# A two-layer start, a longer first gather, an earlier load and another ScalarE order in a DLRM tower kernel

## The chip, the core and the metric

The kernel runs on 1 core of one Trainium2 chip. The metric is the device time of one execution in microseconds (us). A core has five engines that run their own instruction lists and meet at semaphores: TensorE (PE in the rows; its weight loads are PEld), VectorE (DVE), ScalarE (ACT), GpSimd (POOL) and SyncE (SP), which here only issues transfers (its queue is SPq in the rows). SBUF is the on-chip memory of 128 partitions, PSUM the accumulator memory that TensorE writes.

## What is computed

2048 samples (B) each have 32 table indices. The 32 gathered rows of 16 numbers form `e` (B, 32, 16). Three compressed-interaction layers follow, each made of products of the embedding with the layer before it, summed with weights; then a small dense tower:

```python
x0 = e; xk = x0
for W in (W0, W1, W2):            # W: (32, hk_1, 64), hk_1 = 32, 64, 64
    xk = relu(einsum('bmd,bhd,mhk->bkd', x0, xk, W))
    outs.append(sum(xk, axis=2))
z = concatenate(outs, axis=1)     # (B, 192)
h = concatenate([z, dense_ctx], axis=1)
h = maximum(h @ W_top1 + b_top1, 0); h = maximum(h @ W_top2 + b_top2, 0)
y = h @ W_top3
```

Everything is float32.

## The kernel before, in words

**Tiles and steps.** A tile is 128 samples; there are 16. A step `s` is half of a tile's 16 embedding components: 32 steps, each with 1024 columns (8 components by 128 samples). For each step three layers are computed, written (layer, step) below.

**The data of a step.** GpSimd gathers the embedding rows of a tile with one indirect transfer for each table (32 a tile, 16 a step: `gather_half`) into one of two `emb` buffers. ScalarE copies a step's half into `emb4` (`copy_emb`), TensorE transposes it into PSUM (`transpose`, bank pair `tr`), and ScalarE copies that to `x0t` (`take_x0`). SyncE stores `x0t` to DRAM in five transfers (`store_rows`, lines 172 to 176), waits until they have landed, and reads it back as shifted windows: five window tiles into `rep_a` in two loads (`load_a`, groups of three and of two tiles, three buffers), three window tiles into `rep_b` (`load_b`, two buffers).

**The products and the layers.** Layer 0 multiplies `tr` with five window tiles. For layers 1 and 2 ScalarE moves the layer before from its accumulator to `x_sb` (`keep_x`, four instructions), makes a copy with the 32-partition groups swapped, `s_sb` (`keep_s`, four instructions), and puts both in PSUM, as `x_ps` (`show_x`) and `s_ps` (`show_s`); each is multiplied with the eight window tiles. VectorE makes the products in groups of one to three tiles in three `slot` buffers in turn (`product`, line 331; the group numbers count from 0 within a layer: layer 0 has 2 groups, layers 1 and 2 have 5, the first 3 from `x_ps`). GpSimd makes the rest: four tiles of layer 1 from `rep_a` and three of layer 2 from `rep_b`, each one instruction into `pool_prod` (`products`, line 291). TensorE multiplies every product tile with its weights and sums in an accumulator (`layer_of`, line 391): in layer 1 it takes GpSimd's tiles ahead of group 3, in layer 2 ahead of everything else.

**The order.** Every engine's order is written out by hand in its own loop, and must fit the table `ORDER` (line 43), by which slots and accumulators are given out. In a step TensorE and VectorE go through layer 1 of step s, layer 0 of step s+1 and layer 2 of step s-1; TensorE does the transposes for step s+2 within that layer 2, ahead of its group 1 (`TR_SLOT`). ScalarE's loop is at lines 576 to 600, GpSimd's at 305 to 309: products of (1, s+1), products of (2, s), then the 16 gathers of `gather_half(s + 5)`, which run out after s = 26. SyncE's is at 221 to 239. Half of the steps also have a reduction of layers 0 and 1 on VectorE (line 341) and a quarter one of layer 2 (line 348). After the last step comes the dense tower (lines 447 to 477 on TensorE).

In these loops an engine's waits are in order: whatever stands behind a waiting instruction waits too.

## Time and profile before

| | us |
|---|---|
| device time, median of 3 runs (lowest, highest) | 1358.09 (1350.57, 1359.32) |
| device time of the profiled execution | 1353.8 |
| its span | 1352.0 |
| busy: TensorE / VectorE / GpSimd / ScalarE | 1146.5 / 1109.0 / 985.5 / 859.4 |
| share of the span | 85% / 82% / 73% / 64% |
| mean granted TensorE clock, share of 2.4 GHz | 0.984 |

The profiled execution takes 1.8 us beside its span and lies 4.3 us below the median. A busy share is a mean over a start (to about 125 us), 28 steps that are much alike, four last steps without gathers, and the dense tower (the last 60 us, in which GpSimd and VectorE have next to nothing to do). Time in which an engine issues a transfer is not counted as busy in these shares except for the instruction itself: each gather of GpSimd shows 0.94 us busy, and the next one starts 1.25 us after it.

### The profile page before, as it was taken

Reading aid. Unit: us, or ns where it says so; the run is one execution under the profiler, and the core shown is the slowest. Engines: PE = TensorE matmul, PEld = TensorE weight load, DVE = VectorE, ACT = ScalarE, POOL = GpSimd, SP = SyncE. Lnnn points to the kernel's source line nnn. Section 1 sums busy time; section 2 is a strip of 40 time slices with the busy share of each in tenths; the row PEclk is TensorE's granted clock in tenths of the full one; section 3 lists DMA queues with packets and bytes.
Section 4 is the critical chain, followed back from the end, with each engine's and each line's share of the span. In section 5 each row is a group of like instructions: output and inputs, shape, how many; then the busy total and the mean of one; then the engine's idle time right before and its main releaser. Section 6 shows DMA issues by size and latency. Waiting matters only on the chain.

```text
span 1352.0 us, 13650 instructions
## 1 busy us (share of the span) xinstructions
PE 1146.5 (85%) x5136; PEld 405.6 (30%) x5136; DVE 1109.0 (82%) x409; ACT 859.4 (64%) x861; POOL 985.5 (73%) x582
## 2 busy tenths in 40 slices
PE   0065899998988889999988998899999888999898
PEld 0021333333333333333333333333333333333243
DVE  0155799999989998999999998899899898999810
ACT  0146666666776777766667777766666776776432
POOL 7758888888888888888888888778888886444100
PEclk9987999999999999999999999999999999999999
DMA  2333333333444443333334444433333443332000
GB/s 47 140 146 104 127 102 124 116 127 143 145 146 147 146 146 130 108 120 124 116 139 148 147 144 146 145 115 103 124 113 138 147 144 146 143 143 99 26 6 0
DMA packets 44185, 162.96 MB, mean 121 GB/s; under 512 B 14580, under 2 KB 26612, under 8 KB 31816
## 3 DMA queue, kind: packets, MB, share of 16 engines
q1 hardware_dynamic: 27736, 157.87, 31.1%
q0 software_dynamic: 16384, 4.23, 3.2%
q8 instruction: 40, 0.66, 0.2%
q14 instruction: 25, 0.20, 0.0%
HBM read 142.64 MB, written 19.41 MB: 120 GB/s over the span
## 4 chain that ended last, share of the span: by engine, by line
PE 43%; DVE 17%; issue 17%; ACT 15%; POOL 4%; DMA 2%; SPq 0%; DVEq 0%; ACTq 0%; POOLq 0%
PE acc L391 37%; DVE slot L331 16%; ACT s_sb L523 9%; POOL emb L270 3%; PE tr L385 2%; ACT x_ps L532 2%; ACT relu L547 1%; POOL pool_prod L291 1%; DMA rep_b<-rows_dram 1%; PE s_ps L468 1%; DVE z L341 1%; ACT s_ps L539 1%; PE x_ps L468 1%; PE tr L468 1%; DMA rep_a<-rows_dram 0%
## 5 line engine op out<-in xcount | busy, mean ns | idle before, releaser
L391 PE MATMUL acc<-slot,w_sb 128*64 128x512 f32 x3840 | 874.3, 603 | 148.0 <-DVE slot L331 147.9
L270 POOL DMA_INDIRECT emb<-in_tbl,ids_sb x512 | 484.5, 946 | 152.4 <-issue 148.5
L391 PEld LDWEIGHTS acc<-slot,w_sb 128*64 128x64 f32 x3840 | 285.1, 138 | 702.5 <-issue 585.6
L331 DVE TENSOR_TENSOR slot<-x_ps,rep_a 128x3072 f32<-128x3072 f32 (+1 forms) x128 | 355.1, 2816 | 65.1 <-ACT x_ps L532 64.8
L291 POOL TENSOR_TENSOR pool_prod<-s_sb,rep_a 128x4096 f32<-128x4096 f32 x32 | 285.9, 8935 | 116.5 <-ACT s_sb L523 116.4
L523 ACT ACTIVATE s_sb<-x_sb 32x1024 f32<-32x1024 f32 x256 | 270.2, 1055 | 3.9
L511 ACT ACTIVATE x_sb<-acc 64x512 f32<-64x512 f32 x256 | 151.5, 592 | 141.7 <-PE acc L391 139.2
L331 DVE TENSOR_TENSOR slot<-x_ps,rep_b 128x3072 f32<-128x3072 f32 x64 | 214.5, 3351 | 31.7 <-PE acc L391 25.6
L331 DVE TENSOR_TENSOR slot<-tr,rep_a 128x3072 f32<-128x3072 f32 x64 | 177.5, 2813 | 71.0 <-DMA rep_a<-rows_dram 64.8
L291 POOL TENSOR_TENSOR pool_prod<-s_sb,rep_b 128x3072 f32<-128x3072 f32 x32 | 216.1, 6754 | 14.4 <-ACT s_sb L523 14.4
L331 DVE TENSOR_TENSOR slot<-s_ps,rep_a 128x3072 f32<-128x3072 f32 (+2 forms) x96 | 216.4, 2281 | 7.2 <-PE acc L391 6.8
L391 PE MATMUL acc<-pool_prod,w_sb 128*64 128x512 f32 x896 | 205.5, 597 | 5.0 <-POOL pool_prod L291 5.0
L547 ACT ACTIVATE relu<-x_sb 64x1024 f32<-64x1024 f32 x64 | 128.0, 2001 | 18.5 <-DVE z L341 17.5
L539 ACT ACTIVATE s_ps<-s_sb 128x1024 f32<-128x1024 f32 x64 | 67.9, 1062 | 73.7 <-DVE slot L331 73.7
L391 PEld LDWEIGHTS acc<-pool_prod,w_sb 128*64 128x64 f32 x896 | 67.9, 138 | 132.8 <-issue 126.1
L331 DVE TENSOR_TENSOR slot<-s_ps,rep_b 128x3072 f32<-128x3072 f32 x32 | 107.1, 3348 | 0.2 <-PE acc L391 0.2
L496 ACT ACTIVATE x0t<-tr 128x1024 f32<-128x1024 f32 x32 | 32.9, 1028 | 109.6 <-PE tr L385 109.5
L487 ACT ACTIVATE emb<-emb 128x1024 f32<-128x1024 f32 x32 | 63.5, 1985 | 49.3 <-DMA emb<-in_tbl,ids_sb 48.6
L532 ACT ACTIVATE x_ps<-x_sb 128x1024 f32<-128x1024 f32 x64 | 65.9, 1029 | 32.0 <-DVE slot L331 31.2
L563 ACT ACTIVATE relu<-acc 64x512 f32<-64x512 f32 x64 | 67.2, 1049 | 21.7 <-PE acc L391 20.9
L385 PE MATMUL tr<-ident,emb 128*128 128x128 f32 x256 | 35.8, 284 | 47.0 <-ACT emb L487 47.0
L385 PEld LDWEIGHTS tr<-ident,emb 128*128 128x128 f32 x256 | 28.1, 143 | 72.2 <-issue 70.3
(37 smaller groups left out, 163.3 us busy)
## 6 DMA issues: line engine op xcount, KB each, us to landing
rep_a<-rows_dram SPq DMA_DIRECT2D x32, 1536.0 KB, 8.4
rep_b<-rows_dram SPq DMA_DIRECT2D x32, 1536.0 KB, 8.6
rep_a<-rows_dram SPq DMA_DIRECT2D x32, 1024.0 KB, 10.5
rows_dram<-x0t SPq DMA_DIRECT2D x128, 128.0 KB
emb<-in_tbl,ids_sb POOLq DMA_INDIRECT x512
w_sb<-in_W SPq DMA_DIRECT2D x2, 512.0 KB, 4.8
rows_dram<-x0t SPq DMA_DIRECT2D x32, 32.0 KB
z_dram<-z SPq DMA_DIRECT2D x16, 64.0 KB, 1.6
```

The source lines that it names most:

```text
L270: nc.gpsimd.indirect_dma_start(emb[i % 2][:, m, :], None, tables[m][:, :], bass.IndirectOffsetOnAxis(ap=ids_sb[:, i % IDS, m:m + 1], axis= ...
L291: nc.gpsimd.tensor_tensor(pool_prod[layer][:, :, :, :], s_sb[layer][:, :, :].unsqueeze(2).broadcast_to([P, 2, n, CH]), rep_tiles(s, t, n), ...
L331: nc.vector.tensor_tensor(slots[n % NSLOT][:, :, 0:width, :], x[:, :, :].unsqueeze(2).broadcast_to([P, 2, width, CH]), rep_tiles(s, t, wid ...
L385: last = nc.tensor.transpose(tr[:, c, P * d:P * (d + 1)], of, ident[:, :])
L391: last = nc.tensor.matmul(bank[H * c:H * c + H, :], weight, moving[:, c, :], start=start, stop=stop)
L487: nc.scalar.activation(emb4[:, :, :, :], emb[i % 2][:, :, d:d + D // 2].rearrange("p m d -> p d m").unsqueeze(2) .broadcast_to([P, D // 2, ...
L511: last = nc.scalar.activation(x_sb[layer][H * half:H * half + H, c, :], bank[H * c:H * c + H, :], ACT.Relu)
L523: last = nc.scalar.activation(s_sb[layer][QUAD * quad:QUAD * (quad + 1), :, :], x_sb[layer][of:of + QUAD, :, :], ACT.Copy)
L532: nc.scalar.activation(x_ps[:, :, :], x_sb[layer][:, :, :], ACT.Copy).then_inc(x_ready[layer], 1)
L539: nc.scalar.activation(s_ps[:, :, :], s_sb[layer][:, :, :], ACT.Copy).then_inc(s_ready[layer], 1)
L547: nc.scalar.activation(relu01[H * layer:H * layer + H, :, d:d + 2 * DC].rearrange("k b d -> k d b"), x_sb[layer + 1][0:H, :, :].rearrange( ...
L563: last = nc.scalar.activation(relu2[H * half:H * half + H, :, d:d + DC].rearrange("k b d -> k d b"), bank[H * c:H * c + H, :].rearrange("k ...
```

## The change

Four places are touched.

- **Layer 0 of steps 0 and 1 back to back.** `ORDER` begins with (0, 0), (0, 1); TensorE, VectorE and ScalarE follow. The transposed rows of step 1 go to the `s_ps` banks (`x0_ps`), all others to `tr` as before, so that step 1's transposes need not wait for step 0's products.
- **Gathers.** GpSimd issues all 32 gathers of the second tile ahead of its first product, where it issued 20 before and 12 after it.
- **SyncE.** In a step `load_b(s + 1)` with its waits stands ahead of `store_rows(s + 2)`, where it stood behind it.
- **ScalarE.** In the loop `keep_s(1, s + 1)` goes ahead of `take_x0(s + 2)`, where it stood behind it; the first step is written out by hand.

GpSimd's start. L270 rows are gathers, L291 rows its products; `rep_a` marks those of layer 1.

```order
 L298 AFFINE_SELECT ident<-ident 128x128
-L270 DMA emb<-in_tbl,ids_sb 128x16 x52
+L270 DMA emb<-in_tbl,ids_sb 128x16 x64
 L291 TENSOR_TENSOR pool_prod<-s_sb,rep_a 128x4096
-L270 DMA emb<-in_tbl,ids_sb 128x16 x28
+L270 DMA emb<-in_tbl,ids_sb 128x16 x16
 L291 TENSOR_TENSOR pool_prod<-s_sb,rep_a 128x4096
```

Twelve gathers have moved from behind the product of (1, 0) to ahead of it; the number ahead of the product of (1, 1) is 80 in both.

ScalarE from the transfer of layer 1's accumulator to the copy `s_ps` in the loop, before:

```order
L511 ACTIVATE x_sb<-acc 64x512 x4
L487 ACTIVATE emb<-emb 128x1024
L511 ACTIVATE x_sb<-acc 64x512 x4
L496 ACTIVATE x0t<-tr 128x1024
L523 ACTIVATE s_sb<-x_sb 32x1024 x4
L532 ACTIVATE x_ps<-x_sb 128x1024
```

and now:

```order
L510 ACTIVATE x_sb<-acc 64x512 x4
L486 ACTIVATE emb<-emb 128x1024
L510 ACTIVATE x_sb<-acc 64x512 x4
L522 ACTIVATE s_sb<-x_sb 32x1024 x4
L495 ACTIVATE x0t<-tr 128x1024
L531 ACTIVATE x_ps<-x_sb 128x1024
```

The `x0t` copy, which waits for TensorE's transposes, has gone behind the four `s_sb` copies, which do not.

SyncE in one step of its loop, before:

```order
L175 DMA rows_dram<-x0t 4x8x1024 x4
L176 DMA rows_dram<-x0t 8x1024
L189 DMA rep_b<-rows_dram 128x3072
L185 DMA rep_a<-rows_dram 128x3072
L185 DMA rep_a<-rows_dram 128x2048
```

and now:

```order
L189 DMA rep_b<-rows_dram 128x3072
L175 DMA rows_dram<-x0t 4x8x1024 x4
L176 DMA rows_dram<-x0t 8x1024
L185 DMA rep_a<-rows_dram 128x3072
L185 DMA rep_a<-rows_dram 128x2048
```

The `rep_b` load has gone from behind the five stores to ahead of them, in the same queue.

```diff
--- before.py
+++ after.py
@@ -35,15 +35,14 @@
          2: (("x", 0, 3), ("x", 3, 2), ("x", 5, 3), ("s", 0, 3), ("s", 3, 2))}
 X_SLOTS = 3
 TR_SLOT = 1
-AHEAD = 20
 IDS = 4
 F1, F2 = 512, 256
 NB = B // CH
 
-ORDER = [(0, 0)]
+ORDER = [(0, 0), (0, 1)]
 for _s in range(STEPS + 1):
     ORDER += [(1, _s)] if _s < STEPS else []
-    ORDER += [(0, _s + 1)] if _s + 1 < STEPS else []
+    ORDER += [(0, _s + 1)] if 1 <= _s < STEPS - 1 else []
     ORDER += [(2, _s - 1)] if _s >= 1 else []
 RUN = {run: n for n, run in enumerate(ORDER)}
 FIRST_SLOT = {run: sum(len(SLOTS[layer]) for layer, _ in ORDER[:n]) for n, run in enumerate(ORDER)}
@@ -111,6 +110,7 @@
         x_ps = ps("x_ps", [P, 2, CH])
         s_ps = ps("s_ps", [P, 2, CH])
         tr = ps("tr", [P, 2, CH])
+        x0_ps = [s_ps if s == 1 else tr for s in range(STEPS)]
         mlp_banks = [bank[:, c, :] for bank in (tr, x_ps, s_ps) for c in range(2)]
 
         ids_in = [sem(f"ids_in{n}") for n in range(IDS)]
@@ -223,12 +223,12 @@
                     store_z01(s // 2 - 1)
                 if s % 4 == 1 and s >= 5:
                     store_z2((s - 5) // 4)
-                if s + 2 < STEPS:
-                    store_rows(s + 2)
                 if s >= 1:
                     sp.wait_ge(slot_full, x_slots_end(2, s - 1))
                     sp.wait_ge(pool_full[2], s)
                     load_b(s + 1)
+                if s + 2 < STEPS:
+                    store_rows(s + 2)
                 if s + 2 < STEPS:
                     sp.wait_ge(rows_stored, 16 * ROWS_DMAS * (s + 3))
                     for g in range(len(A_GROUPS)):
@@ -298,9 +298,8 @@
             nc.gpsimd.affine_select(out=ident[:, :], in_=ident[:, :], compare_op=ALU.not_equal, fill=1.0,
                                     base=0, pattern=[[-1, P]], channel_multiplier=1).then_inc(ident_made, 1)
             gather(0, range(M))
-            gather(1, range(AHEAD))
+            gather(1, range(M))
             products(1, 0)
-            gather(1, range(AHEAD, M))
             gather_half(4)
             for s in range(STEPS):
                 if s + 1 < STEPS:
@@ -319,7 +318,7 @@
                 if of == "c":
                     dve.wait_ge(x0_ready, s + 1)
                     dve.wait_ge(rep_a_in[s % NA][k], 16 * (s // NA + 1))
-                    x = tr
+                    x = x0_ps[s]
                 elif of == "x":
                     if layer == 1 and t == A_TILES:
                         dve.wait_ge(rep_b_in[s % NB_], 16 * (s // NB_ + 1))
@@ -350,8 +349,9 @@
             dve.wait_ge(w0_in, 32)
             nc.vector.tensor_tensor(w0_sb[:, 1:L0_TILES - 1, :], w0_sb[:, 1:L0_TILES - 1, :],
                                     w0_swap_sb, ALU.add).then_inc(w0_summed, 1)
-            for k in range(len(SLOTS[0])):
-                product(0, 0, k)
+            for s in range(2):
+                for k in range(len(SLOTS[0])):
+                    product(0, s, k)
             for s in range(STEPS + 1):
                 if s < STEPS:
                     for k in range(X_SLOTS):
@@ -363,7 +363,7 @@
                 if s < STEPS:
                     for k in range(X_SLOTS, len(SLOTS[1])):
                         product(1, s, k)
-                if s + 1 < STEPS:
+                if 1 <= s < STEPS - 1:
                     for k in range(len(SLOTS[0])):
                         product(0, s + 1, k)
                 if s >= 1:
@@ -376,13 +376,13 @@
             def transpose(s):
 
                 pe.wait_ge(emb_copied, s + 1)
-                if s > 0:
+                if s >= 2:
                     pe.wait_ge(x0_ready, s)
-                    pe.wait_ge(slot_full, slots_end(0, s - 1))
+                    pe.wait_ge(slot_full, slots_end(0, 0 if s == 2 else s - 1))
                 for c in range(2):
                     for d in range(DC):
                         of = emb4[:, c * DC + d, :, :].rearrange("p g m -> p (g m)")
-                        last = nc.tensor.transpose(tr[:, c, P * d:P * (d + 1)], of, ident[:, :])
+                        last = nc.tensor.transpose(x0_ps[s][:, c, P * d:P * (d + 1)], of, ident[:, :])
                 last.then_inc(transposed, 1)
 
             def pair_tile(bank, weight, moving, start, stop):
@@ -430,19 +430,18 @@
 
             pe.wait_ge(ident_made, 2)
             transpose(0)
+            transpose(1)
             pe.wait_ge(w0_summed, 1)
             layer_of(0, 0)
-            transpose(1)
+            layer_of(0, 1)
             pe.wait_ge(weights_in, 16 * 5)
             for s in range(STEPS + 1):
                 if s < STEPS:
-                    layer_of(1, s)
-                if s + 1 < STEPS:
+                    layer_of(1, s, 2 if s == 0 else None)
+                if 1 <= s < STEPS - 1:
                     layer_of(0, s + 1)
                 if s >= 1:
                     layer_of(2, s - 1, s + 2 if s + 2 < STEPS else None)
-                else:
-                    transpose(2)
 
             pe.wait_ge(mlp_in, 16 * 3)
             pe.wait_ge(z_early_in, 32)
@@ -493,7 +492,7 @@
                 act.wait_ge(transposed, s + 1)
                 if s > 0:
                     act.wait_ge(rows_stored, 16 * ROWS_DMAS * s)
-                nc.scalar.activation(x0t[:, :].rearrange("p (c n) -> p c n", c=2), tr[:, :, :], ACT.Copy)\
+                nc.scalar.activation(x0t[:, :].rearrange("p (c n) -> p c n", c=2), x0_ps[s][:, :, :], ACT.Copy)\
                     .then_inc(x0_ready, 1)
 
             def keep_x(layer, s):
@@ -568,36 +567,44 @@
             copy_emb(0)
             take_x0(0)
             copy_emb(1)
+            take_x0(1)
             keep_x(1, 0)
             show_x(1, 0, None)
             keep_s(1, 0)
-            show_s(1, 0, None)
-            take_x0(1)
-            for s in range(STEPS + 1):
+            keep_relu01(0, 0)
+            show_s(1, 0, (0, 1))
+            keep_x(1, 1)
+            copy_emb(2)
+            keep_s(1, 1)
+            take_x0(2)
+            show_x(1, 1, (1, 0))
+            keep_x(2, 0)
+            keep_s(2, 0)
+            keep_relu01(1, 0)
+            show_s(1, 1, (1, 0))
+            for s in range(1, STEPS + 1):
                 if s >= 2:
                     keep_relu2(s - 2)
-                if s >= 1:
-                    show_x(2, s - 1, (1, s) if s < STEPS else (2, s - 2))
+                show_x(2, s - 1, (1, s) if s < STEPS else (2, s - 2))
                 if s < STEPS:
                     keep_relu01(0, s)
-                if s >= 1:
-                    show_s(2, s - 1, (1, s) if s < STEPS else (2, s - 2))
+                show_s(2, s - 1, (1, s) if s < STEPS else (2, s - 2))
                 if s < STEPS:
                     keep_x(2, s)
                 if s + 2 < STEPS:
                     copy_emb(s + 2)
                 if s + 1 < STEPS:
                     keep_x(1, s + 1)
+                    keep_s(1, s + 1)
                 if s + 2 < STEPS:
                     take_x0(s + 2)
                 if s + 1 < STEPS:
-                    keep_s(1, s + 1)
-                    show_x(1, s + 1, (2, s - 1) if s >= 1 else (1, s))
+                    show_x(1, s + 1, (2, s - 1))
                 if s < STEPS:
                     keep_s(2, s)
                     keep_relu01(1, s)
                 if s + 1 < STEPS:
-                    show_s(1, s + 1, (2, s - 1) if s >= 1 else (1, s))
+                    show_s(1, s + 1, (2, s - 1))
             keep_relu2(STEPS - 1)
 
             act.wait_ge(weights_in, 16 * 5)
```

## Rows read from the trace of the kernel before

**Rows 1.** The page's part 1: busy us (share of the span) and instructions of each engine

```profile
PE 1146.5 (85%) x5136; PEld 405.6 (30%) x5136; DVE 1109.0 (82%) x409; ACT 859.4 (64%) x861; POOL 985.5 (73%) x582
```

**Rows 2.** Waits: engine and line, what it waited for, us in total, times, longest

```profile
POOL pool_prod L291 <- ACT s_sb L523: 130.9, 31, 21.3
...
PE acc L391 <- POOL pool_prod L291: 5.0, 2, 4.0
```

**Rows 3.** Timeline of GpSimd, start: start us, us, engine, line, what [idle before]

```profile
66.60 0.94 POOL L270 DMA_INDIRECT emb<-in_tbl,ids_sb  x1 [0.30 <-issue]
...
80.32 8.93 POOL L291 TENSOR_TENSOR pool_prod<-s_sb,rep_a 128x4096 f32<-128x4096 f32 x1 [12.79 <-ACT s_sb L523]
89.41 0.98 POOL L270 DMA_INDIRECT emb<-in_tbl,ids_sb  x1 [0.16 <-issue]
...
124.10 8.92 POOL L291 TENSOR_TENSOR pool_prod<-s_sb,rep_a 128x4096 f32<-128x4096 f32 x1
```

**Rows 4.** Timeline of GpSimd, one step in the middle

```profile
492.57 8.93 POOL L291 TENSOR_TENSOR pool_prod<-s_sb,rep_a 128x4096 f32<-128x4096 f32 x1 [2.01 <-ACT s_sb L523]
...
529.28 8.94 POOL L291 TENSOR_TENSOR pool_prod<-s_sb,rep_a 128x4096 f32<-128x4096 f32 x1 [1.23 <-ACT s_sb L523]
```

**Rows 5.** Timeline of GpSimd, the product behind the last gather

```profile
1126.94 8.94 POOL L291 TENSOR_TENSOR pool_prod<-s_sb,rep_a 128x4096 f32<-128x4096 f32 x1 [1.36 <-ACT s_sb L523]
```

**Rows 6.** Timeline of ScalarE, the same step in the middle

```profile
487.02 1.03 ACT L496 ACTIVATE x0t<-tr 128x1024 f32<-128x1024 f32 x1 [3.77 <-PE tr L385]
488.08 4.26 ACT L523 ACTIVATE s_sb<-x_sb 32x1024 f32<-32x1024 f32 x4
492.36 1.03 ACT L532 ACTIVATE x_ps<-x_sb 128x1024 f32<-128x1024 f32 x1
```

**Rows 7.** Timeline of VectorE, the same step, and two near the end

```profile
487.00 5.54 DVE L331 TENSOR_TENSOR slot<-s_ps,rep_a 128x3072 f32<-128x3072 f32 x2
493.49 5.55 DVE L331 TENSOR_TENSOR slot<-x_ps,rep_a 128x3072 f32<-128x3072 f32 x2 [0.95 <-ACT x_ps L532]
500.16 3.36 DVE L331 TENSOR_TENSOR slot<-x_ps,rep_b 128x3072 f32<-128x3072 f32 x1 [1.12 <-PE acc L391]
...
1164.86 5.55 DVE L331 TENSOR_TENSOR slot<-x_ps,rep_a 128x3072 f32<-128x3072 f32 x2 [0.94 <-ACT x_ps L532]
...
1201.80 5.56 DVE L331 TENSOR_TENSOR slot<-x_ps,rep_a 128x3072 f32<-128x3072 f32 x2 [0.94 <-ACT x_ps L532]
```

**Rows 8.** Timeline of TensorE, the same step (two matmul records for each float32 matmul)

```profile
506.20 3.60 PE L391 MATMUL acc<-pool_prod,w_sb 128*64 128x512 f32 x16
...
523.63 8.80 PE L391 MATMUL acc<-slot,w_sb 128*64 128x512 f32 x40
```

**Rows 9.** Timeline of SyncE's queue, the same step

```profile
488.14 2.49 SPq L175 DMA_DIRECT2D rows_dram<-x0t  x4
...
491.26 0.33 SPq L189 DMA_DIRECT2D rep_b<-rows_dram  x1
496.47 0.80 SPq L185 DMA_DIRECT2D rep_a<-rows_dram  x2
```

**Rows 10.** The page's part 6: issues, KB each, median us from issue to landing

```profile
rep_a<-rows_dram SPq DMA_DIRECT2D x32, 1536.0 KB, 8.4
rep_b<-rows_dram SPq DMA_DIRECT2D x32, 1536.0 KB, 8.6
```

**Rows 11.** The same view of 40 to 125 us alone

```profile
rep_a<-rows_dram SPq DMA_DIRECT2D x3, 1536.0 KB, 6.0
```

**Rows 12.** Two stretches: us, busy of PE, PEld, DVE, ACT, POOL, then the granted clock

```profile
530.00:604.00 74.00, 67.42 (x316) 24.11 (x314) 70.33 (x27) 52.64 (x54) 61.79 (x37) 1.00 0.38 135
...
826.00:900.00 74.00, 66.58 (x299) 22.43 (x296) 68.82 (x26) 49.09 (x50) 60.74 (x36) 0.95 0.38 131
```

**Rows 13.** Timeline of the start: SyncE's first loads, VectorE's wait for the second ones

```profile
56.77 0.82 SPq L185 DMA_DIRECT2D rep_a<-rows_dram  x2
...
96.78 5.55 DVE L331 TENSOR_TENSOR slot<-tr,rep_a 128x3072 f32<-128x3072 f32 x2 [7.63 <-DMA rep_a<-rows_dram]
```

## The prediction, written before the changed kernel was timed

> **What bounds the kernel now.** I read the busy shares first [rows 1], then the waits [rows 2], then the timelines of one step in the middle [rows 4, 6 to 9], and last those of the start [rows 3, 13]. The shares name no bound: VectorE and TensorE stand at 82% and 85%. GpSimd's 73% misleads most. After each gather, busy 0.94 us, it issues the next 1.24 us after the last one's start: the 28 gathers between 89.41 and 124.10 take 34.69 us [rows 3]. Its own step shows this better: from one product of layer 1 to the next are 36.71 us, of which it waits 1.23 [rows 4]. So it has work for **35.48 us** of each step, while a step takes (1126.94 - 124.10) / 27 = **37.14 us** on average [rows 3, 5]. It waits for ScalarE's `s_sb` 130.9 us in all [rows 2]. TensorE waits for its products only twice, 5.0 us [rows 2]: at present GpSimd is never late, only close to it.
>
> What makes 37.14 is a circle through ScalarE and the transfers. ScalarE ends layer 1's `x_sb`, sits idle 3.77 us for the transposes, copies `x0t` at 487.02, then `s_sb` (4.26) and `x_ps` [rows 6], and VectorE waits 0.95 us for `x_ps` at 493.49 [rows 7]. Then it waits 1.12 us more ahead of the `rep_b` product. The row names PE, which had long been done; the load of `rep_b`, issued at 491.26 [rows 9] and landing 8.6 later [rows 10] at 499.9, fits the start at 500.16 to 0.3 us. Both waits stand in nearly every step.
>
> **ScalarE's order.** `s_sb` goes into the idle 3.77 us: it starts at 483.28 and ends at 487.54, `x0t` follows 0.52 later than before, ending at 488.57, and `x_ps` is ready at 489.6, 3.8 us earlier than at 493.39. VectorE's five products ahead of it end at 492.54 (487.00 + 5.54), so its 0.95 us are gone. What is late next is `x0t` by 0.5 us, for the stores. GpSimd's input comes 4.8 us earlier, which ends its waits of 1 to 2 us a step.
>
> **The load of `rep_b`.** It waits for the third `x_ps` product of layer 2, done at 487.0, so it is issued there and not at 491.26, 4.2 us earlier; its 1.12 us of wait go too. The cost falls on the stores behind it. I bound their delay from below by nothing and from above by the whole 8.6 us in which the load lands. I take a small value: with nothing ahead of it a load of this size lands in 6.0 us [rows 11], so at 493.1, and the stores' own issue goes on until about 491.7. They now land 8.3 us after the first one's issue (488.14 to 496.47); I put the new landing at 498. The `rep_a` load then finds no `rep_b` in front and lands in 6.0 rather than 8.4 [rows 10, 11]: at 504, where before it was 504.9. The two effects cancel.
>
> **What VectorE and TensorE could then do.** VectorE's busy time is 1109.0 / 32 = 34.7 us a step [rows 1]. TensorE runs 76 matmul records (16 + 36 + 12 + 12) and eight short transposes (1.0 us) in the 17.43 us from 506.20 to 523.63 [rows 8], 0.216 us a record. A step has 30 + 7 product tiles with four records each, 148, so it needs 148 x 0.216 + 1.0 = 33.0 us. Both are below GpSimd's 35.48. So the saved 2.1 us a step cannot all be kept: **GpSimd becomes the bound**, at 35.5 us a step, and 1.66 us a step are kept. I check that the circle closes with its product as zero: TensorE takes it at 8.95 and reaches the end of layer 2's third group 17.43 + 20 x 0.216 = 21.7 later, at 30.7. That frees the slot in which VectorE's next layer 1 begins (three slots, so never more than three groups ahead). Its groups end at 34.0, 36.2 and 39.5 (5.54 us for two, 3.3 for the third [rows 7]); TensorE is through the third at 42.2 and waits 2.2 us for GpSimd's next product, which comes at 35.5 + 8.95 = 44.4. In that same step the transposes end at 26.7, `s_sb` for the next product at 27.2, 8 us before GpSimd can start, and `x0t` at 28.2. With 15.5 us for stores and load (above: 504 - 488.6) `rep_a` is there at 43.7. TensorE wants layer 0's first group 32 records behind the product, at 51.3, so VectorE must begin it by 47.9: the nearest margin, 4 us.
>
> **The start.** The 12 gathers move into the 12.79 us in which GpSimd waited at 80.32 [rows 3]. The 64th gather ends at 66.60 + 12 x 1.24 + 0.94 = 82.4, so the first product starts 2.1 us later than now. Then come 9.1 us (80.32 to 89.41) and 16 gathers, 19.8: the product of (1, 1) starts at **111.3** instead of 124.10, 12.8 earlier. Its input must be there. Layer 0 of step 1 needs the second `rep_a`. Its stores cannot be issued before the first loads (56.77 [rows 13]) let `x0t` go, and then lie behind 4 MB of loads, so I put it at 80 (before: 96.78 [rows 13]). Layer 0 of step 1 is then through TensorE at about 87, `s_sb` ready at 96: 15 us to spare. What is paid is VectorE's first layer 1, which begins near 85 instead of 76, and about 7 us in which it waits for the first `s_ps`, whose copy now stands behind layer 2's `s_sb`. Both are covered by GpSimd, whose next products reach TensorE at 120 and 156 when it is ready at about 111 and 154. Without that cover they would cost up to 9 + 7 us once.
>
> **The sum.** From 111.3, 27 steps of 35.48 give 1069.3 for the product that now starts at 1126.94 [rows 5]: 57.6 us gained. No gathers are left then. VectorE begins the next layer 1 30.7 later instead of 37.92 (1164.86 [rows 7]): 7.2. The step after is VectorE's own 35.0 (36.94 between the two rows, less both waits): 1.9. The last layers and the tower are not changed, with 0.7 us in the one step left. The total is 67.4. I take off 1.4 for a last step without a reduction, in which VectorE must wait for slots: **66 us**. 1353.8 - 66 = 1287.8 us. The median of the runs shown is 4.3 above the profiled execution. Some of it is TensorE's clock, which in one stretch had a mean of 0.95 between its levels of 1.2 and 2.4 GHz where it was 1.00 elsewhere [rows 12]. A bound on GpSimd hides such a dip up to 8 us, so I leave the forecast at **1288**, against the median of 1358.1.
>
> **Rivals.**
> 1. *The stores wait behind `rep_b`.* This one comes out slower. A circle runs from `x0t` through stores and `rep_a` to layer 0 and back: a step lasts at least 15.8 + D (28.2 less 12.4, which is 47.9 one step earlier), D from `x0t` to `rep_a`. Now D is 504.9 - 488.05 = 16.9; I expect 15.5. It decides above 19.7. If the stores moved only after `rep_b` had landed (495.7) and then took all of their 8.3 us, `rep_a` would be there at 512.4: D = 24, a step of 40, so 27 x 2.9 = 78 us more than now, less the 21 gained at both ends, 1411. Slower than before it is above D = 22. For it: all go through one queue, and a `rep_a` load behind a `rep_b` takes 8.4 rather than 6.0. Against it: D has the room worked out above. 4%. The Trainium skill says, in "DMA: Bandwidth & Descriptors", section "Two DMAs through the same engine are not ordered", that descriptors of one queue start in order but are pipelined. By that rule the stores would indeed begin behind the load, yet behind its reads alone, and the forecast would stand.
> 2. *Another circle holds the step above 35.5*, for instance a `x_ps` or slot wait that I count 1 us too short, or TensorE's clock. TensorE needs 33.3 of 35.5 us from product to product; where the mean clock is 0.95 that becomes 35.1, and only below does it bind. At 36.0 to 36.5 a step the time is 1302 to 1315. 12%.
> 3. *The steady steps keep their 37.14* because a wait only moves. Then the start's 12.8 us are left, 1341. 6%.
> 4. *VectorE, now denser, slows GpSimd's instructions.* Against it: a product lasts 8.93 at 80.32, where VectorE has just begun, and 8.93 or 8.94 among busy steps [rows 3 to 5]. 2%, with rival 2's prices.
> 5. *The start stalls as much as it gains and the rest gains nothing*: within 1%. 4%.
>
> **Numbers.** The forecast has 72%, with its own range of 1280 to 1297: three us for the start, four for the tail, three for the mean of 27 steps. Within 1%, about what a measurement of this kernel can tell from no change, is 1344.5 to 1371.7. Faster by more: the forecast and rivals 2, 3 and 4, 92%; same 4%; slower 4%. The range of 8 in 10 takes in the forecast's own and most of rival 2: 1279 to 1312.
>
> **What would show it.** GpSimd's products of layer 1 should start 35.5 us apart with hardly an idle time before them up to the 28th, the second at 111 and the 28th at 1069; its waits for ScalarE should shrink from 130.9 to 50 to 75 us, all behind the last gather. TensorE should wait for `pool_prod` in nearly every step, 1 to 2 us, 10 at the first. VectorE's waits for `x_ps` and ahead of the `rep_b` product should be gone or hidden. SyncE should issue `rep_b` ahead of the stores and `rep_a` within 11 us of `x0t`. The prediction is wrong if a product of GpSimd waits for `s_sb` in the middle, or if VectorE waits for `rep_a` there.

## The result

| | before | changed |
|---|---|---|
| device time, median of the runs | 1357.17 us (4 runs, 1350.57 to 1359.32) | 1288.27 us (4 runs, 1288.21 to 1288.96) |
| ratio, 95% interval | | 0.9501 [0.9468, 0.9535] |
| span of the profiled execution | 1352.0 us | 1287.2 us |
| busy TensorE / VectorE / GpSimd / ScalarE | 1146.5 / 1109.0 / 985.5 / 859.4 | 1135.4 / 1106.8 / 987.1 / 859.1 |
| mean granted TensorE clock | 0.984 | 0.993 |

The changed kernel is 5.0% faster. The same work is done in busy times that are nearly the same; 64.8 us of idle time are gone from the span.

### The profile after

First GpSimd's waits and those for it, in the view of waits of the changed kernel (engine and line, what it waited for, us in total, times, longest). These answer to [rows 2].

```profile
PEld acc L391 <- POOL pool_prod L291: 77.8, 28, 6.0
...
POOL pool_prod L291 <- ACT s_sb L522: 63.7, 4, 19.3
...
PE acc L391 <- POOL pool_prod L291: 53.1, 28, 5.1
...
DVE slot L330 <- ACT x_ps L531: 3.9, 1, 3.9
```

GpSimd's waits for ScalarE have fallen from 130.9 us in 31 times to 63.7 in 4, and TensorE's for GpSimd have risen from 2 times to 28. The roles are exchanged. The timeline of GpSimd shows the same; its rows answer to [rows 3 to 5].

```profile
82.43 8.92 POOL L291 TENSOR_TENSOR pool_prod<-s_sb,rep_a 128x4096 f32<-128x4096 f32 x1
111.25 8.89 POOL L291 TENSOR_TENSOR pool_prod<-s_sb,rep_a 128x4096 f32<-128x4096 f32 x1
...
146.72 8.95 POOL L291 TENSOR_TENSOR pool_prod<-s_sb,rep_a 128x4096 f32<-128x4096 f32 x1
...
1036.05 8.96 POOL L291 TENSOR_TENSOR pool_prod<-s_sb,rep_a 128x4096 f32<-128x4096 f32 x1
...
1071.63 8.97 POOL L291 TENSOR_TENSOR pool_prod<-s_sb,rep_a 128x4096 f32<-128x4096 f32 x1
...
1099.14 8.97 POOL L291 TENSOR_TENSOR pool_prod<-s_sb,rep_a 128x4096 f32<-128x4096 f32 x1 [11.84 <-ACT s_sb L522]
```

No product has a wait in brackets until the gathers have run out. The second of layer 1 starts at 111.25 and the 28th at 1071.63: 27 steps of 35.57 us. Where the 64.8 us came from can be read at three points: 124.10 has become 111.25 (12.9 us), 1126.94 has become 1071.63 (55.3 us, so 42.4 between them), and 9.5 us came behind that.

One step in the middle, TensorE, of the changed kernel (start us, us, engine, line, what, idle time before it and what ended it). It answers to [rows 8].

```profile
506.80 2.79 PE L391 MATMUL acc<-slot,w_sb 128*64 128x512 f32 x12 [0.34 <-DVE slot L330]
511.44 3.65 PE L391 MATMUL acc<-pool_prod,w_sb 128*64 128x512 f32 x16 [1.85 <-POOL pool_prod L291]
```

and of the same step ScalarE and SyncE's queue:

```profile
489.89 4.25 ACT L522 ACTIVATE s_sb<-x_sb 32x1024 f32<-32x1024 f32 x4
494.16 1.03 ACT L495 ACTIVATE x0t<-tr 128x1024 f32<-128x1024 f32 x1
495.22 1.03 ACT L531 ACTIVATE x_ps<-x_sb 128x1024 f32<-128x1024 f32 x1
```

```profile
491.86 0.32 SPq L189 DMA_DIRECT2D rep_b<-rows_dram  x1
495.29 3.04 SPq L175 DMA_DIRECT2D rows_dram<-x0t  x4
498.37 0.83 SPq L176 DMA_DIRECT2D rows_dram<-x0t  x1
503.66 0.80 SPq L185 DMA_DIRECT2D rep_a<-rows_dram  x2
```

ScalarE has no idle time in front of `x0t` now, where [rows 6] showed 3.77 us. The load of `rep_b` goes 3.4 us ahead of the first store. From that store to the end of the wait behind the stores are 8.37 us, against 8.33 in [rows 9]. This step is a short one and that of [rows 9] a long one, so the two do not show what the load ahead costs: from 200 to 1090 us the same distance is 7.62 us in the median before (24 steps, 7.43 to 8.47) and 8.67 now (25 steps, 8.16 to 9.63). The stores take about 1.05 us longer behind the load. Part 6 of the page, the last number being the median us from issue to landing, shows both loads landing faster now that they are no longer under way together:

```profile
rep_a<-rows_dram SPq DMA_DIRECT2D x32, 1536.0 KB, 5.7
rep_b<-rows_dram SPq DMA_DIRECT2D x32, 1536.0 KB, 6.0
```

They were 8.4 and 8.6 [rows 10].

### The profile page after: what moved, and what is told of

Its sections match the earlier page's. It is cut to its first block, busy times and chain, and to the rows that moved or that the text cites. A ratio compares the mean times of both kernels' runs of the same rounds, so it can differ in the third digit from the quotient of the medians.

```text
span 1287.2 us, 13650 instructions
## 1 busy us (share of the span) xinstructions
PE 1135.4 (88%) x5136; PEld 388.8 (30%) x5136; DVE 1106.8 (86%) x409; ACT 859.1 (67%) x861; POOL 987.1 (77%) x582
## 4 chain that ended last, share of the span: by engine, by line
POOL 31%; PE 26%; ACT 24%; issue 12%; DMA 3%; DVE 2%; SPq 1%; ACTq 0%; DVEq 0%; POOLq 0%
PE acc L391 21%; POOL pool_prod L291 19%; POOL emb L270 12%; ACT x_sb L510 9%; ACT s_sb L522 6%; ACT emb L486 4%; ACT x0t L495 2%; DMA rows_dram<-x0t 2%; ACT x_ps L531 2%; DVE slot L330 2%; PE s_ps L467 1%; DMA rep_a<-rows_dram 1%; SPq L175 1%; PE x_ps L467 1%; PE tr L467 1%
## 5 line engine op out<-in xcount | busy, mean ns | idle before, releaser
L391 PE MATMUL acc<-slot,w_sb 128*64 128x512 f32 x3840 | 856.5, 598 | 42.4 <-DVE slot L330 42.2
L270 POOL DMA_INDIRECT emb<-in_tbl,ids_sb x512 | 485.2, 948 | 152.8 <-issue 151.0
L391 PEld LDWEIGHTS acc<-slot,w_sb 128*64 128x64 f32 x3840 | 272.9, 138 | 593.3 <-issue 530.2
L291 POOL TENSOR_TENSOR pool_prod<-s_sb,rep_a 128x4096 f32<-128x4096 f32 x32 | 286.5, 8952 | 49.7 <-ACT s_sb L522 49.3
L330 DVE TENSOR_TENSOR slot<-s_ps,rep_a 128x3072 f32<-128x3072 f32 (+2 forms) x98 | 222.2, 2295 | 35.8 <-PE acc L391 16.4
L330 DVE TENSOR_TENSOR slot<-tr,rep_a 128x3072 f32<-128x3072 f32 (+1 forms) x62 | 172.7, 2816 | 67.9 <-DMA rep_a<-rows_dram 56.9
L291 POOL TENSOR_TENSOR pool_prod<-s_sb,rep_b 128x3072 f32<-128x3072 f32 x32 | 216.5, 6765 | 14.4 <-ACT s_sb L522 14.4
L546 ACT ACTIVATE relu<-x_sb 64x1024 f32<-64x1024 f32 x64 | 127.2, 1987 | 18.5 <-DVE z L340 17.5
L391 PEld LDWEIGHTS acc<-pool_prod,w_sb 128*64 128x64 f32 x896 | 62.6, 138 | 190.6 <-issue 112.8
L340 DVE TENSOR_REDUCE z<-relu 128x128 f32<-128x2048 f32 x16 | 36.4, 2276 | 0.0
```

Of the source, the lines that this page charges most:

```text
L270: nc.gpsimd.indirect_dma_start(emb[i % 2][:, m, :], None, tables[m][:, :], bass.IndirectOffsetOnAxis(ap=ids_sb[:, i % IDS, m:m + 1], axis= ...
L291: nc.gpsimd.tensor_tensor(pool_prod[layer][:, :, :, :], s_sb[layer][:, :, :].unsqueeze(2).broadcast_to([P, 2, n, CH]), rep_tiles(s, t, n), ...
L330: nc.vector.tensor_tensor(slots[n % NSLOT][:, :, 0:width, :], x[:, :, :].unsqueeze(2).broadcast_to([P, 2, width, CH]), rep_tiles(s, t, wid ...
L391: last = nc.tensor.matmul(bank[H * c:H * c + H, :], weight, moving[:, c, :], start=start, stop=stop)
L546: nc.scalar.activation(relu01[H * layer:H * layer + H, :, d:d + 2 * DC].rearrange("k b d -> k d b"), x_sb[layer + 1][0:H, :, :].rearrange( ...
```

## The experiments

The theory: the changed kernel is paced by GpSimd, from its first product on; before, it was paced by a circle (a chain of waits that comes back to its start one step later) through `x0t`, the stores, `rep_b` and `x_ps`. The rivals: the parts simply add up, or some other circle holds the step. Each run below was timed beside the kernel before on the same chip, and each ratio is against that.

### Each part of the loop alone, and both

ScalarE's order alone, in the kernel before:

```diff
                 if s + 1 < STEPS:
                     keep_x(1, s + 1)
+                    keep_s(1, s + 1)
                 if s + 2 < STEPS:
                     take_x0(s + 2)
                 if s + 1 < STEPS:
-                    keep_s(1, s + 1)
                     show_x(1, s + 1, ...)
```

> The kernel before with ScalarE's order alone changed in its loop (s_sb of layer 1 ahead of x0t). Theory (two waits in series on VectorE, the second one set by x0t, the stores and the rep_b load behind them): the 0.95 us wait for x_ps goes, but rep_b is loaded 0.5 us later, since x0t is, so the wait ahead of the rep_b product grows from about 1.1 to about 2.5 us. A step gets 0 to 0.5 us longer: 1354 to 1368 us, no gain by itself. Rival (each part keeps its own share): about 1 us a step less, 1330 us.

Measured: 1420.17 us, ratio 1.0435 [1.0385, 1.0485]. The direction was the theory's, the size was not: 61 us slower than the kernel before beside it, where the expected range ended 9 us above that. VectorE and TensorE in one of its steps, and SyncE's queue, show why:

```profile
474.45 5.54 DVE L331 TENSOR_TENSOR slot<-x_ps,rep_a 128x3072 f32<-128x3072 f32 x2
483.19 3.36 DVE L331 TENSOR_TENSOR slot<-x_ps,rep_b 128x3072 f32<-128x3072 f32 x1 [3.19 <-PE acc L391]
```

```profile
486.60 5.39 PE L391 MATMUL acc<-slot,w_sb 128*64 128x512 f32 x12 [3.70 <-DVE slot L331]
```

```profile
471.75 2.62 SPq L175 DMA_DIRECT2D rows_dram<-x0t  x4
474.41 0.50 SPq L176 DMA_DIRECT2D rows_dram<-x0t  x1
475.01 0.33 SPq L189 DMA_DIRECT2D rep_b<-rows_dram  x1
```

The wait for `x_ps` is gone, but `rep_b`, issued at 475.01, lets the product begin only at 483.19: the wait ahead of it has become 3.2 us here and 4.3 in the next step, more than the 2.5 expected. VectorE's start is earlier, the load's is not. So TensorE has one gap of 3.7 to 4.7 us where it had two. The two and the records behind them, in the kernel before:

```profile
497.00 4.51 PE L391 MATMUL acc<-slot,w_sb 128*64 128x512 f32 x20 [1.28 <-DVE slot L331]
503.57 2.79 PE L391 MATMUL acc<-slot,w_sb 128*64 128x512 f32 x12 [2.07 <-DVE slot L331]
```

Behind the one gap the 12 records take 5.39 us here, where in the kernel before they take 2.79. That is a clock of 1.2 instead of 2.4 GHz: from 486.60 to 492.00 us the granted clock is 0.50, and its mean from 200 to 1000 us is 0.93 where it was 0.99. In the 19 steps between 212 and 926 us these 12 records take 4.14 to 5.39 us, 4.88 in the mean, so the clock costs about 2.1 us a step. It can lie in the circle, since the next transposes and the next `x0t` come behind these records. The sizes fit: GpSimd's products of layer 1 come 39.29 us apart in the mean, 2.15 more than 37.14. No run kept the gap and the clock both, so this share of the clock is a reading and not shown by itself. The Trainium skill ("TensorE: Matmul & The Clock Gate", its part 1) says that the array falls to 1.2 GHz when it has been idle and comes back under sustained work; the trace agrees, with up to 5.39 against 2.79 us for the same records.

The `rep_b` load ahead of the stores alone:

```diff
+                if s >= 1:
+                    ...
+                    load_b(s + 1)
                 if s + 2 < STEPS:
                     store_rows(s + 2)
-                if s >= 1:
-                    ...
-                    load_b(s + 1)
```

> The kernel before with the rep_b load ahead of the stores in SyncE's loop, nothing else. Theory: the wait ahead of the rep_b product goes, the 0.95 us for x_ps stays: 36.0 to 36.3 us a step, 1325 to 1332 us. Rival (the stores pay for it behind the load): no gain or slower, with VectorE waiting for rep_a at the tr products.

Measured: 1318.49 us, ratio 0.969 [0.9656, 0.9725], 6.5 us better than the theory's best. The rival falls, as no wait for `rep_a` came up in the middle. VectorE, two steps:

```profile
484.26 5.55 DVE L331 TENSOR_TENSOR slot<-x_ps,rep_a 128x3072 f32<-128x3072 f32 x2 [0.95 <-ACT x_ps L532]
489.74 3.35 DVE L331 TENSOR_TENSOR slot<-x_ps,rep_b 128x3072 f32<-128x3072 f32 x1
...
519.76 5.55 DVE L331 TENSOR_TENSOR slot<-x_ps,rep_a 128x3072 f32<-128x3072 f32 x2 [1.92 <-ACT x_ps L532]
```

The wait for `rep_b` is gone and that for `x_ps` has stayed, as expected. GpSimd's products of layer 1 run from 124.81 to 1094.80 here, 35.93 us a step, a little under the 36.0 to 36.3 of the expectation.

Half of the rival is true, however: the stores do pay. SyncE's queue in one step:

```profile
441.88 0.32 SPq L189 DMA_DIRECT2D rep_b<-rows_dram  x1
442.92 2.60 SPq L175 DMA_DIRECT2D rows_dram<-x0t  x4
454.18 0.80 SPq L185 DMA_DIRECT2D rep_a<-rows_dram  x2
```

From the first store to the end of the wait are 11.26 us. In the 18 steps (from 200 to 1090 us) in which the load goes 1.0 us ahead of the first store it is 11.2 in the median, in the 6 in which it goes 2.7 ahead 8.6, and with the load behind the stores 7.6. So the delay is 3.6 us when the load is close and 1 us when it is not; nobody waits for it here, because `rep_a` has that much time to spare.

Both, with the old start:

> Both of the above in the kernel before, with the old start. Theory (GpSimd becomes the bound at 35.5 us a step, started at about 124 rather than 111): 12 to 14 us above the changed kernel, 1300 to 1303 us, more than the sum of the two single changes. Rival (no bound by GpSimd; the two gains add up to 2.1 us a step): 1285 to 1295.

Measured: 1302.32 us, ratio 0.9576 [0.9542, 0.961]. Its products start at 124.71 and 1084.76, 35.56 us a step: GpSimd's pace again, begun later. So ScalarE's order loses 61 us without the early `rep_b` and gains 16 us with it (1318.5 to 1302.3): the parts do not add up.

### The same from the other side: one part of the changed kernel undone

`rep_b` behind the stores again, all else as changed:

> The changed kernel with rep_b behind the stores again; ScalarE's new order, the start and the gathers stay. Theory (x0t later, so rep_b later, then a gap on TensorE of over 3 us behind which its clock is at 1.2 GHz, as in the run with ScalarE's order alone): the whole gain and more is lost, 1400 to 1412 us, with a mean granted clock near 0.93. Rival (the start's head start or GpSimd's pace covers it): 1290 to 1300.

Measured: 1407.03 us, ratio 1.0374 [1.0316, 1.0431], mean clock of the profiled execution 0.938. TensorE:

```profile
475.21 5.39 PE L391 MATMUL acc<-slot,w_sb 128*64 128x512 f32 x12 [4.27 <-DVE slot L330]
```

The theory holds, with the same slow 5.39 us behind a gap of 4.27. The early start still counts: this is 13.1 us less than the 1420.17 of the same loop with the old start.

ScalarE's loop in the old order, all else as changed:

> The changed kernel with x0t ahead of s_sb on ScalarE in the loop again; rep_b ahead of the stores, the start and the gathers stay. Theory: as the run with rep_b alone, less the start's 13 us: 1303 to 1307 us, VectorE waiting 0.95 to 1.9 us a step for x_ps. Rival (once rep_b is early ScalarE's order is worth nothing): 1288.

Measured: 1305.66 us, ratio 0.9622 [0.9569, 0.9675], as the theory had it: 17 us above the changed kernel.

### The start

Gathers alone, in the kernel before:

```diff
-            gather(1, range(AHEAD))
+            gather(1, range(M))
             products(1, 0)
-            gather(1, range(AHEAD, M))
```

> The kernel before with all 32 gathers of the second tile ahead of GpSimd's first product, nothing else. Theory: TensorE's 4 us wait at 133 for the second product of layer 1 and what stood behind it go, once: 5 to 12 us less, 1344 to 1352; the steps keep their 37.1. Rival (the first product, 2 us later, delays what follows): 0 to 3 us slower.

Measured: 1351.42 us (10 runs, 1341.09 to 1356.41), ratio 0.994 [0.9914, 0.9966]: 8 us less, as the theory said; the interval allows 5 to 12. GpSimd's second product starts at 112.52, and TensorE's wait at 133 is gone. Of the 11.6 us won there 8.8 are left at the 28th product (1118.18 against 1126.94).

Gathers undone in the changed kernel:

> The changed kernel with the gathers as before (20 of the second tile ahead of the first product, 12 behind it). Theory (GpSimd sets the pace from the start, so every us it idles at the start is paid in full): GpSimd idles 13 to 14 us ahead of its first product and the product of (1, 1) starts at about 125 instead of 111: 1301 to 1303 us. Rival (something else paces the start): less than 5 us lost.

Measured: 1303.38 us, ratio 0.9593 [0.9544, 0.9643], 0.4 us above the expected range. The second product starts at 124.77 and the 28th at 1084.48: 13.5 us later than 111.25 and 12.9 later than 1071.63. What GpSimd idles at the start is paid in full. This kernel differs from the one with both loop changes and the old start only in the two-layer start, and in the order of ScalarE's first step that goes with it. The two take 1303.38 and 1302.32: **layer 0 of two steps back to back is worth nothing by itself**. With the gathers moved and the loop changed that pair was not run. An estimate from the starts of GpSimd's second product, 112.52 with the gathers alone and 111.25 in the changed kernel, is 1.3 us.

The start with the old loop:

> The changed kernel with the loop's two changes undone (x0t ahead of s_sb on ScalarE, rep_b behind the stores); the two-layer start and the gathers stay. Theory: the start's gain alone, steps of 37.1: 1338 to 1343 us. Rival (the start gains nothing by itself): 1354.

Measured: 1346.64 us (10 runs, 1343.10 to 1349.60), ratio 0.991 [0.9887, 0.9933]. The rival falls. The median lies 4 us above the theory's range, but that range was counted down from 1353.8, the profiled execution of the kernel before. Beside the median on this chip, 1359.69, the gain is 13.1 us, which is all of the 12.9. In the two profiled executions the 28th products start at 1119.65 and 1126.94, only 7.3 us apart; single executions differ by 6.5 us in this kernel and by 13.5 in the one before, so this pair does not show that a part was lost.

The same comparison can be made in four loops. The medians with the old and the new start are 1359.69 and 1346.64 in the old loop, 1420.17 and 1407.03 with ScalarE's order alone, 1318.49 and 1305.66 with the early `rep_b` alone, 1302.32 and 1288.27 with both: 13.1, 13.1, 12.8 and 14.1 us. (Three of these pairs come from different chips, on which the kernel before had medians of 1357.2 to 1360.7.) So the start's gain is about the same in all four loops, whoever paces them, unlike the loop's two edits, which do not add. What is open is the share of layer 0 back to back: beside the gathers alone in the old loop, 1351.42, this run is 4.8 us faster, but the two intervals overlap.

### GpSimd's share taken away

Fewer gathers:

```diff
-                for m in ms:
+                for m in [m for m in ms if i < 2 or m % 8 != 7]:
```

with the two waits on `gathered` counted accordingly. This kernel leaves out four of the 32 gathers of each tile from the third tile on, so it computes something else; only its time is of use.

> The changed kernel without 4 of the 32 gathers of each tile from the third tile on (those tables' rows are left as they were, so this part of the input is not read anew). GpSimd's own need falls by 2 x 1.24 = 2.5 us a step, to 33.1. Theory: the bound goes over to VectorE, 34.5 to 34.9 us a step with its waits for slots: 1265 to 1273 us, and TensorE no longer waits for pool_prod. Rival (the steps are held by another circle at 35.5): no change, 1288.

Measured: 1264.29 us, ratio 0.9308 [0.9258, 0.9359], 24 us under the changed kernel, 1 us under the expected range. Its waits:

```profile
POOL pool_prod L291 <- ACT s_sb L522: 108.0, 27, 19.5
...
PE acc L391 <- DVE slot L330: 64.3, 80, 14.0
...
PE acc L391 <- POOL pool_prod L291: 2.4, 1, 2.4
```

TensorE waited for GpSimd 28 times and does so once now; GpSimd waits again. VectorE is busy 796.56 of the 800 us between 200 and 1000, where in the changed kernel it is 778.13. So the next bound is VectorE, and it stands some 24 us under the present one. The rival, another circle at 35.5, is out.

A tile moved instead of left out. GpSimd makes three of layer 1's `s` tiles and VectorE two in one group, in the steps for which `fewer` holds:

```diff
+def fewer(layer, s):
+    return layer == 1 and s % 4 == 3
+
+def pool_tiles(layer, s):
+    return (0, 3) if fewer(layer, s) else POOL_TILES[layer]
+
+def groups(layer, s):
+    return SLOTS[1][0:3] + (("s", 3, 2), SLOTS[1][4]) if fewer(layer, s) else SLOTS[layer]
```

`product` and `layer_of` then take `groups(layer, s)` for `SLOTS[layer]`, and `products` and `layer_of` take `pool_tiles(layer, s)` for `POOL_TILES[layer]`.

> The changed kernel with one of GpSimd's four layer-1 tiles given to VectorE in the steps s % 4 == 3, those in which VectorE has no reduction. GpSimd needs 2.24 us less in one step of four, 35.0 on average, VectorE 1.1 more in that step, 34.8 on average. Theory: both are nearly full, 27 x 0.5 = 12 to 15 us less: 1273 to 1277 us. Rival (VectorE's longer step costs as much as GpSimd gains): 1285 to 1290.

Measured: 1274.60 us, ratio 0.9382 [0.9334, 0.9431], as the theory said. A product of three tiles takes 6.76 to 6.79 us instead of 8.96, and TensorE waits for GpSimd 21 times, 36.5 us.

> As the run with one layer-1 tile given to VectorE in a quarter of the steps, but in every odd step. GpSimd then needs 34.4 us a step on average, VectorE 34.6 + 0.55 = 35.1 with its reductions. Theory: the bound has gone over to VectorE and it is a little worse than with a quarter: 1275 to 1282 us. Rival (GpSimd's share still decides): 1258 to 1264.

Measured: 1275.41 us, ratio 0.94 [0.9348, 0.9452], inside the theory's range. VectorE is busy 800.00 of the 800 us from 200 to 1000, and TensorE waits for GpSimd once, 0.7 us: the bound has gone over.

The condition was then `s % 8 in (1, 3, 7)`:

> One layer-1 tile given from GpSimd to VectorE in three steps of eight (s % 8 = 1, 3, 7). The run with a quarter of the steps was still paced by GpSimd, the one with half by VectorE, both near 1275. Theory (the two bounds cross between them): GpSimd alone would give 1267, VectorE alone, at 0.8 us for each shifted step above the 1264 of the run with fewer gathers, about 1273; so 1270 to 1274 us. Rival (the crossing costs waits of both): 1275 or more.

Measured: 1269.40 us (6 runs, 1268.70 to 1271.91), ratio 0.9345 [0.932, 0.937], 0.6 us under the theory's range; the rival falls. Both are nearly full now (busy us in the stretch of TensorE, its weight loads, VectorE, ScalarE and GpSimd, then the granted clock):

```profile
200.00:1000.00 800.00, 769.40 (x3586) 267.71 (x3584) 800.00 (x295) 603.06 (x599) 691.02 (x414) 1.00 0.40 143
```

VectorE has no idle time, and TensorE waits for GpSimd 7.1 us in 8 times. This version leaves nothing out and is faster than both kernels: 19 us, 1.5%, under the changed one.

## Why the prediction came out

Forecast 1288, measured 1288.27. Its steps, with what each measured (not all came as said):

- **GpSimd becomes the bound.** Shown by three things together: its products have no wait before them until the gathers end, while TensorE waits for them 28 times; the step is 35.5 us with both loop edits under either start (35.56 and 35.54 with the old gathers); and 24 us are gained when its work is cut, 14 when a part is moved. The 13 us paid for idle time put back at the start fit too, but do not tell, as the start is worth 13 us in every loop. Its pace is 35.57 us, not 35.48; over 27 steps that is 2.4 us, the largest miss in the sum. Products and gathers are each a little longer than before (8.952 us rather than 8.935 in the mean, and 0.948 a gather rather than 0.946), so rival 4, if it is at work, is worth no more than this.
- **The start.** The first product at 82.4 is at 82.43, the second at 111.3 is at 111.25. The second `rep_a`, put at 80, let VectorE go on at 81.46. `s_sb` was ready at 100.1 and not at 96, which left 11 us to spare instead of 15. VectorE waited 6.3 us for the first `s_ps`, where 7 was said.
- **The wait of TensorE for the first of these products** was put at 9 to 10 us and is 5.1. The step that failed is the sequence of TensorE's first two layers 1: I had them done at 111, and the last record before the product ended at 115.1, because layer 0 of step 1 and the transposes behind it came 3 to 4 us later. It changed nothing, being covered by GpSimd.
- **`rep_b` and the stores.** The load lands in 6.0 us as taken. The stores are held up by 1.05 us in the median, and I had allowed about a microsecond. `rep_a` lands in 5.7 rather than 6.0. From the end of `x0t` (495.19) to `rep_a` (503.66 + 5.7) are 14.2 us in the step shown, 14.5 with the median of the stores, where I had 15.5. So the rival in which the stores wait had a little more room against it than I gave, but its mechanism is real: with the load 1.0 us ahead of the stores they lose 3.6 us, and at the start, where the stores go out at 58.10 behind 4 MB of loads issued from 56.75 on, they take until 75.59, 17.5 us. The Trainium skill says ("DMA: Bandwidth & Descriptors", section "Two DMAs through the same engine are not ordered") that descriptors of one queue start in order but are pipelined; the traces agree, in that the stores lose 1 to 3.6 us behind a load that needs 6.0 to 7.0 us to land, and not all of it. They do not tell whether order or shared bandwidth costs it.
- **ScalarE's order.** Its gain, `x_ps` ahead of VectorE's need, came as worked out. But I costed the later `x0t` at 0.5 us and as cancelled, without asking what it does where `rep_b` is behind it. By itself this edit loses 61 us. The sum was not touched, since both edits are made together; as a statement on the parts, "saved 2.1 us a step", of which each edit has its share, it was wrong.
- **The tail.** 8.4 us expected behind the 28th product (9.8 less 1.4), 9.5 measured. The next layer 1 of VectorE begins 31.1 after it (30.7 said), and the two steps after last 34.98 and 34.96 (35.0 said). No wait for slots came in the last step, for which I had taken 1.4 off.
- **The misses partly cancel**: 2.3 us less gained than said by the pace, 1.1 more in the tail, so 64.8 instead of 66. The median of the changed kernel, 0.7 us under its own profiled execution (1288.96), does the rest. That it fell on 1288 to a third of a microsecond is partly luck.
- **TensorE's clock.** I left the forecast at the profiled execution's scale because a bound on GpSimd hides dips of the clock. The changed kernel's four runs lie within 0.75 us, those of the kernel before within 8.75. The run with a quarter of the tiles moved, still paced by GpSimd, has 0.8. That fits, but no run changed the clock alone, so it is a reading and not shown.

Of the rivals, the third (the steady steps keep their 37.14) was made real by undoing the loop's changes: 1346.6 us, not the 1341 that I gave it. The gain of 12.8 us was right (13.1 beside the median of that chip); wrong was to take it off the profiled execution, 1353.8, in a kernel whose median lies 4 to 6 us higher.

## What to carry to other kernels

Count an in-order engine's time from the start of one piece of work to the next, with the gaps in which it issues, and take off only what the trace calls a wait: here that turned a busy share of 73% into 35.5 us of a step of 37.1, and showed both the next bound and how much of the gain could be kept. Two edits on one circle must be costed together and apart: the one that moves work ahead of a wait on one engine can make another engine's transfer late, and alone cost 4% where with its partner it gains 1%. A delay is read over all steps and not from one: the step shown said 8.37 against 8.33 us, the medians say 8.67 against 7.62. A forecast for a kernel is counted from the median of its runs, unless the change removes what makes them differ. When two engines bound a kernel in turn, an uneven split (one tile in three steps of eight) finds the crossing that no fixed split can.

## What was not expected of the hardware

A gap on TensorE of 3.7 to 4.7 us, once a step, was followed in each of the 19 steps between 212 and 926 us by matmuls at a lower clock: 12 records in 4.14 to 5.39 us, 4.88 in the mean. In the kernel before, with a gap of about 1.3 and one of 1.6 to 3.2 us in a step, the same 12 records took 2.79 or 2.80 us in 22 of the 26 steps from 169 to 1101 us and 4.30 to 4.49 in four. So where the two gaps ran together into one, the lower clock came in every step, cost about 2.1 us each time, and the mean clock fell from 0.99 to 0.93. The length of the gap does not decide it alone: the four slow ones stood behind gaps of 2.02 to 2.45 us, while the longest, 3.21 us at 391.56, was followed by 2.80 us. What else decides was not tried.

Small stores behind a large load in the same queue were delayed by more the closer the load was: 1 us when it had gone out about 3 us ahead of them, 3.6 us when it had gone out 1.0 us ahead.
